# Half-width column tiles in the filter stage, a normalisation moved from ScalarE to VectorE, and an attention product on four tiles

## The chip, the cores and the metric

The kernel runs on one Trainium2 chip, on its 8 NeuronCores, each of which takes one image of the batch; the cores do not exchange anything. The time is that of the device in microseconds for the slowest core. A core has TensorE (PE; its weight loads are listed apart as PEld), VectorE (DVE), ScalarE (ACT), GpSimd (POOL) and a queue for transfers, SyncE (SP). They run side by side and wait for each other through semaphores. Matrix products go to PSUM, a memory of eight banks per core; everything else lies in SBUF.

## The reference

Per core, x is 512 channels by 128 x 128. Group normalisation, 32 groups, runs before each of two layers, and each layer's result is added to x.

```
# layer 0, attention of one head of 64 channels, S = 128*128 positions
A = Wa x + ba;  Bm = Wb x + bb;  V = Wv x + bv
G = einsum('ms,ns->mn', A, softmax(Bm, over s))
Z = G @ softmax(V, over n)              # x = x + Z

# layer 1, on the group-normalised x, per channel
y = upsample by 2 in both directions with a 12-tap filter (128 x 128 becomes 266 x 266) * 4
y = clip(leaky_relu(y + bias, 0.2) * sqrt(2), -256, 256)
y = filter with 12 taps in both directions, keep every second # x = x + y
```

## The kernel before

A core treats its 512 channels in four units of 128, each two stages long. In the **attention stage** a block is four columns of the image (512 positions). A first pass over 32 blocks multiplies with Wb, takes exponentials and transposes, and `sum_block` adds the products for the matrix G; it multiplies 64-column weights into partitions 0 to 63 and 64 to 127 of PSUM for the two heads. A second pass over 32 blocks (`values`) multiplies a block with Wv, and `z` multiplies the exponentials `ev_` (in the profile `p`) with `gaug`, the matrix G of both heads on the diagonal of a 128-row array, with a column of ones each. `subtract_max` (from `tspr`) and `v_t` (from `xb` and `bv_row`) stand behind it in TensorE's order.

In the **filter stage** the 128 channels go in 16 batches of 8 images. An image is 128 x 128; up-sampled, 266 x 266, that is twice 128 rows and a remainder of REM = 10. Both directions of both filters are matrix products with banded matrices. Data that passed through ScalarE and VectorE or GpSimd as a high and a low float16 part need three products (`mm3`), or, where two halves are packed, four of 138 columns (`mm4`). The steps of an image are:

- `up_rows`: three products of 266 columns from `xn_2` to bank 6. ScalarE copies them out twice: `t1_whole` (profile: pt) in float32, `t1_high` (profile: t) in float16; GpSimd makes the low part (`t1_low`). The transfers of `swap_rows` pack the halves.
- `up_columns`: eight products of 138 columns, `up_a` and `up_b`, to two banks; ScalarE applies bias and slope into `yb`, VectorE clips it.
- `down_rows`: four float32 products of `yb` with `dn_t`, 64 and 69 columns wide, each of which the hardware does in two passes; every second image also the remainder rows' six small products `dr`.
- `down_columns`: per batch 48 products of `z1` with `dn`, then the addition to xh (`add_out`).
- The remainder rows and columns of the 8 images are gathered by GpSimd (`keep_rows` into `t1r`, `keep_columns` into `yc`) and multiplied once a batch as 80 rows (RR = IMG * REM).

The code is written out; each engine runs its own list in program order, and that order is set by the `batch` function of each engine. In TensorE's, image i has first `up_columns` of image i, then `down_rows` of image i - 2 with the three products of `up_rows` for the next batch's image i between its four. `norm`, `xn_high` and `norm_low` make the normalised input of batch j + 2: ScalarE computes it in float32 (`xn`, L685) and in float16 (`xn_2`, L690) in halves of four images, in images 0, 2, 4 and 6; GpSimd subtracts the two. `means`, `keep_busy` and `first_rows` are the products for the statistics, products whose result nobody reads, and the first batch's up rows.

Of the kernel before, what the change touches and what calls it, by code (L numbers as in the profile page):

```python
# [10 lines left out]
P = 128  # L11
# [22 lines left out]
RR = IMG * REM  # L34
# [14 lines left out]
def attention_then_filters(nc, x, WaT, ba, WbT, bb_, WvT, bv, bias, fup, fdn, out):  # L49
# [8 lines left out]
    with ctx:  # L58
# [6 lines left out]
        def sem(name):  # L65
# [65 lines left out]
        yr_2 = [t[0:RR, :, :].rearrange("p a b -> p (a b)").bitcast(fp16).rearrange("p (t u) -> p t u", t=2) for t in xb_]  # L131
        zs_ = [t[:, :].rearrange("p (w h m) -> p w h m", w=WB, h=HPU) for t in pt_]
# [13 lines left out]
        t1r = sb("t1r", [P, 2, 2, REM, IMG], fp16)  # L146
        yb = sb("yb", [P, YRING, 2, UP])
        yc = sb("yc", [P, 2, 2, 2, REM, IMG], fp16)
        yr = sb("yr", [RR, 2, UP])
        yrb = (tspr[0][0:RR, :, :, :].rearrange("p w h m -> p (w h m)").bitcast(fp32)[:, 0:2 * REM * IMG]  # L150
               .rearrange("p (t q i) -> p t q i", t=2, q=REM))
# [19 lines left out]
        z_ps = [ps[:, i:i + 2, :].rearrange("p b (w n) -> p (b w) n", w=2) for i in (2, 4)]  # L171
# [253 lines left out]
        def _(pool):  # L425
# [6 lines left out]
            nc.gpsimd.memset(bv_row4[:], 0.0)  # L432
            nc.gpsimd.memset(ones_row[:], 0.0)
# [53 lines left out]
            def keep_columns(g, i, par):  # L487

                if i % 2:
                    pool.wait_ge(s_yc, IMG * g + i + 1)  # L490
                    high, low = (yc[:, par, t, :, :, i - 1:i + 1].rearrange("p c q i -> p i c q") for t in range(2))
# [39 lines left out]
            def keep_rows(g, par, half):  # L531
                pool.wait_ge(s_t1, IMG * g + (half + 1) * HALF)
                i = slice(half * HALF, (half + 1) * HALF)
                for t in range(2):
                    last = nc.gpsimd.tensor_copy(t1r[:, par, t, :, i], t1[:, par, t, i, 2 * P:UP].rearrange("p i q -> p q i"))  # L535
# [63 lines left out]
        def _(act):  # L599
# [65 lines left out]
            def filters(u, more):  # L665
# [16 lines left out]
                def norm(j, gr, h):  # L682
                    c = slice(h * HALF, (h + 1) * HALF)
                    act.wait_ge(s_xn, 2 * (NBAT * u + j - 1) + h + 1)
                    act.activation(xn[:, c, :], xh[:, bass.ds(j * IMG + h * HALF, HALF), :], ACT.Identity,  # L685
                                   scale=r1[:, gr:gr + 1], bias=nmr1[:, gr:gr + 1]).then_inc(s_xs, 1)

# [104 lines left out]
        def _(dve):  # L792
# [216 lines left out]
            def filters(u, more):  # L1009
# [117 lines left out]
                def batch(j, par, before, after):  # L1127
                    g = NBAT * u + j
                    for i in range(IMG):
# [21 lines left out]
                        if before(1) and i in (3, 7):  # L1151
                            add_out(g - 1, j - 1, i // 4, o_ps)
# [390 lines left out]
```

## Time and profile before

| | us |
|---|---|
| median of 3 runs | 1820.86 |
| lowest and highest | 1820.84, 1895.95 |
| the profiled execution, its time | 1821.46 |
| its span on the slowest core (core 0) | 1819.7 |
| spans of the eight cores | 1803.3 to 1819.7 |
| granted TensorE clock, mean of the cores | 0.988 to 0.996 |

The profile is of one execution on core 0. In its rows, PE and PEld times include the time an instruction is in the pipeline, so that the pace of a group is read from one start to the next and not from the mean duration. An x behind a row counts instructions; a float32 product counts twice. The highest of the three runs is a disturbed one and takes part in no comparison.

### The profile page before, as it was taken

The numbers are of one execution on the slowest core, as the hardware profiler recorded it, in microseconds if no ns is written. First come the engines' busy times: TensorE is split into PE (matmuls) and PEld (weight loads), VectorE is DVE, ScalarE is ACT, GpSimd is POOL, SyncE is SP. The second block draws the span as 40 slices with busy tenths as digits, with TensorE's granted clock in tenths as the row PEclk, the third lists the DMA queues.
The fourth block names the chain that finished last, engine by engine and source line by source line (L and its number), as shares of the span: only waits on it lengthen the run. The fifth ranks groups of instructions, "written<-read, shape, count | busy, mean of one in ns | idle before, by whom it ended". The sixth has DMA issues, their size and how long they took to land.

```text
span 1819.7 us, 53837 instructions; the slowest of 8 cores (1803.3 to 1819.7 us)
## 1 busy us (share of the span) xinstructions
PE 1663.5 (91%) x20800; PEld 1430.4 (79%) x20844; DVE 1263.3 (69%) x3092; ACT 1561.2 (86%) x3137; POOL 1245.0 (68%) x2155
## 2 busy tenths in 40 slices
PE   0699989999999989999999998999999998999998
PEld 0356689999956669999975667999996566899998
DVE  5796766666688676676679767766668967666654
ACT  0598889999888979999979897999988897999995
POOL 3256778888645768888845666878864566888884
PEclk9999999999999999999999999999999999999998
DMA  8500016555510004555540001555552000233332
GB/s 250 155 1 1 24 46 149 152 141 151 142 48 1 2 24 109 140 154 154 151 118 2 1 2 53 145 130 154 154 133 82 2 1 1 48 89 85 75 86 74
DMA packets 250930, 156.08 MB, mean 86 GB/s; under 512 B 10932, under 2 KB 242356, under 8 KB 250676
## 3 DMA queue, kind: packets, MB, share of 16 engines
q1 hardware_dynamic: 249280, 152.22, 32.2%
q8 instruction: 167, 2.74, 0.6%
q14 instruction: 87, 0.71, 0.2%
q10 hardware_dynamic: 1396, 0.41, 0.1%
HBM read 71.71 MB, written 33.55 MB: 58 GB/s over the span
## 4 chain that ended last, share of the span: by engine, by line
PE 60%; ACT 16%; DMA 7%; issue 6%; POOL 5%; SPq 4%; DVE 3%; POOLq 0%; DVEq 0%; ACTq 0%
PE ps L1203 56%; DMA p<-t 6%; PE ps L1258 4%; ACT t L636 3%; ACT yb L713 3%; ACT pt L676 2%; POOL t L529 2%; SPq L318 2%; ACT t L680 2%; ACT xb L641 2%; ACT tspr L645 1%; POOL t1r L535 1%; SPq L315 1%; ACT xn L690 1%; POOL xn L516 1%
## 5 line engine op out<-in xcount | busy, mean ns | idle before, releaser
L1203 PE MATMUL ps<-dn_t,yb 128*128 128x64 f32 (+1 forms) x4096 | 628.9, 257 | 0.0
L1203 PEld LDWEIGHTS ps<-dn_t,yb 128*128 128x128 f32 x4096 | 587.7, 192 | 1.9 <-issue 1.4
L1203 PE MATMUL ps<-up,xn 128*128 128x266 f16 x1536 | 409.5, 278 | 9.1 <-DVE xn L1083 5.8
L529 POOL TENSOR_TENSOR t<-pt,t 128x266 f16<-128x266 f32 x480 | 327.3, 682 | 125.7 <-ACT t L680 120.6
L713 ACT ACTIVATE yb<-ps,bias_b 128x532 f32<-128x532 f32 x512 | 363.3, 710 | 32.7 <-PE ps L1203 25.6
L286 DVE TENSOR_SCALAR yb<-yb 128x532 f32<-128x532 f32 x512 | 249.4, 487 | 162.2 <-ACT yb L713 160.8
L482 POOL TENSOR_TENSOR xh<-xh,pt 128x512 f32<-128x512 f32 x124 | 205.1, 1656 | 102.1 <-DVE pt L946 102.1
L1203 PE MATMUL ps<-up_a,t 128*128 128x138 f16 x1920 | 254.5, 223 | 17.1 <-DMA p<-t 16.8
L1203 PE MATMUL ps<-up_b,p 128*128 128x138 f16 x1920 | 254.3, 223 | 0.0
L472 POOL COPY xn<-xh 128x448 f32<-128x448 f32 x128 | 123.0, 961 | 189.7 <-PE ps L1203 134.1
L1203 PEld LDWEIGHTS ps<-up,xn 128*128 128x128 f16 x1536 | 221.8, 145 | 14.4 <-DVE xn L1083 6.9
L1094 DVE TENSOR_TENSOR z<-ps,z 128x512 f16<-128x512 f32 x256 | 175.6, 686 | 64.8 <-ACT z L695 59.2
L676 ACT ACTIVATE pt<-ps 128x266 f32<-128x266 f32 x480 | 189.7, 395 | 35.3 <-PE ps L1203 28.3
L680 ACT ACTIVATE t<-ps 128x266 f16<-128x266 f32 x512 | 198.2, 392 | 0.0
L1203 PEld LDWEIGHTS ps<-gaug,p 128*128 128x128 f32 x1024 | 133.2, 190 | 62.7 <-issue 40.6
L695 ACT ACTIVATE z<-ps 128x512 f16<-128x512 f32 x256 | 154.8, 605 | 16.1 <-PE ps L1203 16.1
L516 POOL TENSOR_TENSOR xn<-xn 128x256 f16<-128x256 f32 x240 | 165.3, 700 | 0.0
L1203 PEld LDWEIGHTS ps<-up_a,t 128*128 128x128 f16 x1920 | 143.2, 98 | 19.8 <-issue 17.5
L1203 PEld LDWEIGHTS ps<-up_b,p 128*128 128x128 f16 x1920 | 153.0, 97 | 0.0
L636 ACT ACTIVATE t<-xc,sc 128x512 f32<-128x512 f32 x128 | 150.0, 1172 | 0.0
L1203 PEld LDWEIGHTS ps<-xn,pt 128*64 128x64 f32 x2048 | 70.5, 138 | 98.6 <-issue 88.4
L493 POOL CAST yc<-yb 128x40 f16<-128x40 f32 x256 | 102.5, 400 | 61.4 <-DVE yb L286 61.4
(175 smaller groups left out, 3758.9 us busy)
## 6 DMA issues: line engine op xcount, KB each, us to landing
xc<-in_x SPq DMA_DIRECT2D x64, 512.0 KB, 5.3
xh<-in_x SPq DMA_DIRECT2D x60, 512.0 KB, 6.3
p<-t SPq DMA_DIRECT2D x240, 128.0 KB, 2.5
out<-xh SPq DMA_DIRECT2D x60, 512.0 KB, 3.9
t<-t SPq DMA_DIRECT2D x120, 128.0 KB, 2.5
xn<-in_x SPq DMA_DIRECT2D x8, 512.0 KB, 6.8
xh<-in_x SPq DMA_DIRECT2D x8, 256.0 KB, 4.0
out<-xh SPq DMA_DIRECT2D x8, 256.0 KB, 2.6
```

Source lines behind the costliest of these rows:

```text
L286: return nc.vector.tensor_scalar(v, v, CLAMP, -CLAMP, ALU.min, ALU.max)
L472: nc.gpsimd.tensor_copy(xhb[par][:, :, 0:P - LATE], xh_wc[:, bass.ts(k, WB), 0:P - LATE])
L482: nc.gpsimd.tensor_tensor(xv, xv, zs_[par][:].rearrange("p w h m -> p w (h m)"), ALU.add).then_inc(s_x1, 1)
L516: return nc.gpsimd.tensor_tensor(xn_2[:, par, 1, c, :], xn[:, c, :], xn_2[:, par, 0, c, :], ALU.subtract)
L529: nc.gpsimd.tensor_tensor(t1[:, par, 1, i, :], t1w[i % 2], t1[:, par, 0, i, :], ALU.subtract).then_inc(s_t1, 1)
L636: act.activation(xcb[r].rearrange("p (w h) -> p w h", w=WB), xc_wh[:, bass.ts(k, WB), :], ACT.Identity, bias=nm0).then_inc(s_xv, 1)
L676: act.activation(t1w[i % 2], ps[:, bank, 0:UP], ACT.Copy).then_inc(s_tw, 1)
L680: act.activation(t1[:, par, 0, i, :], ps[:, bank, 0:UP], ACT.Copy).then_inc(s_th, 1)
L695: act.activation(z1[:, p // 2, 0, p % 2 * 2:p % 2 * 2 + 2, :, :].rearrange("p r c h -> p (r c h)"), dz_ps[p % 2], ACT.Copy).then_inc(s_zh, 1)
L713: act.activation(yb[:, i % YRING, :, :], y_ps[i % 2], ACT.Prelu, alpha=SLOPE, bias=bias_b[:, bass.ds(c0 + i, 1)]).then_inc(s_y, 1)
L1094: nc.vector.tensor_tensor(lo, dz_ps[p % 2], hi, ALU.subtract).then_inc(s_z1, 1)
L1203: return nc.tensor.matmul(o, l, r, start=start, stop=stop, skip_group_check=share)
```

## The change

Every product of the filter stage is issued as two: columns 0 to 63 of the weights into partitions 0 to 63 of PSUM, and columns 64 to 127 into partitions 64 to 127 (`mm2`), with the same moving data. So that the remainder's products can be halved too, they are padded from 80 to 128 rows (REMP = 16 for REM = 10). The product `z` of the second attention pass becomes sixteen products per block instead of four: for each of the four columns, both halves of the output rows and both heads, each with 64 rows, 64 weight columns and 65 moving columns; the two heads now write to different banks. In batches from the third of a unit on, the float32 normalisation is done by VectorE (`norm_next`, in images 0 and 4) and ScalarE keeps the float16 one (in images 2 and 6).

```diff
-RR = IMG * REM
+REMP = 16
+RR = IMG * REMP
...
+        HALVES = [slice(0, HEAD), slice(HEAD, P)]
...
-        z_ps = [ps[:, i:i + 2, :].rearrange("p b (w n) -> p (b w) n", w=2) for i in (2, 4)]
+        z_ps = [ps[:, i:i + 2, 0:WB * (HEAD + 1)].rearrange("p h (w n) -> p w h n", w=WB) for i in (2, 4)]
...
-                nc.gpsimd.tensor_tensor(yrb[:, par, :, :], v[:, 2 * P:UP].unsqueeze(2).to_broadcast([RR, REM, IMG]),
-                                        own[:].unsqueeze(1).to_broadcast([RR, REM, IMG]), ALU.mult).then_inc(s_yrc, 1)
+                nc.gpsimd.tensor_tensor(yrb[:, par, :, :], v[:, 2 * P:2 * P + REMP].unsqueeze(2).to_broadcast([RR, REMP, IMG]),
+                                        own[:].unsqueeze(1).to_broadcast([RR, REMP, IMG]), ALU.mult).then_inc(s_yrc, 1)
...
-                        when = (4, 5, 6, 7) if first else (0, 2, 4, 6)
+                        when = (5, 7) if first else (2, 6)
...
-                            h, high = divmod(when.index(i), 2)
-                            if high:
-                                xn_high(j + 2, par, 1, h)
-                            else:
-                                norm(j + 2, 1, h)
+                            xn_high(j + 2, par, 1, when.index(i))
...
+                def norm_next(j, h):
+                    c = slice(h * HALF, (h + 1) * HALF)
+                    dve.wait_ge(s_xn, 2 * (NBAT * u + j - 1) + h + 1)
+                    nc.vector.tensor_scalar(xn[:, c, :], xh[:, bass.ds(j * IMG + h * HALF, HALF), :], r1[:, 1:2],
+                                            nmr1[:, 1:2], ALU.mult, ALU.add).then_inc(s_xs, 1)
...
                         clip_image(g, i)
+                        when = (4, 6) if first else (0, 4)
+                        if i in when and after(2):
+                            norm_next(j + 2, when.index(i))
...
+            def mm2(o, l, r, start):
+
+                for t in (slice(0, HEAD), slice(HEAD, P)):
+                    last = mm(o[t], l[:, t], r, start, True, share=True)
+                return last
...
-                mm(o, lh, rh, first, True, share=True)
-                mm(o, lh, rl, False, True, share=True)
-                return mm(o, ll, rh, False, True, share=True)
+                mm2(o, lh, rh, first)
+                mm2(o, lh, rl, False)
+                return mm2(o, ll, rh, False)
...
-                        last = mm(z_ps[par][:, w, 0:HPU * (HEAD + 1)], ev_[par][:, w * H:(w + 1) * H],
-                                  gaug[:].rearrange("p h m -> p (h m)"), True)
+                        for q, rows in enumerate(HALVES):
+                            for h, d in enumerate(HALVES):
+                                last = mm(z_ps[par][rows, w, h, :], ev_[par][d, w * H + q * HEAD:w * H + (q + 1) * HEAD],
+                                          gaug[d, h, :], w == 0, True, share=True)
```

`mm4`, `down_rows`, `up_rows`, `means`, `keep_busy` and the remainder's products call `mm2` in the same way, and t1r, yc and yr are set to zero once at the start.

TensorE's order for one image of the filter stage with its down rows (dn_t), up rows (up,xn) and remainder rows (dr), before:

```order
1480 L1203 MATMUL ps<-up_a,t 128x138 x2
1481 L1203 MATMUL ps<-up_b,p 128x138 x2
1482 L1203 MATMUL ps<-up_a,t 128x138 x2
1483 L1203 MATMUL ps<-up_b,p 128x138 x2
1484 L1203 MATMUL ps<-dn_t,yb 128x64
1485 L1203 MATMUL ps<-up,xn 128x266
1486 L1203 MATMUL ps<-dn_t,yb 128x69
1487 L1203 MATMUL ps<-up,xn 128x266
1488 L1203 MATMUL ps<-dn_t,yb 128x64
1489 L1203 MATMUL ps<-up,xn 128x266
1490 L1203 MATMUL ps<-dn_t,yb 128x69
1491 L1203 MATMUL ps<-dr,xb 128x2x5 x6
```

The same place of the changed kernel, on TensorE:

```order
1480 L1206 MATMUL ps<-up_a,t 64x138 x4
1481 L1206 MATMUL ps<-up_b,p 64x138 x4
1482 L1206 MATMUL ps<-up_a,t 64x138 x4
1483 L1206 MATMUL ps<-up_b,p 64x138 x4
1484 L1206 MATMUL ps<-dn_t,yb 64x64 x2
1485 L1206 MATMUL ps<-up,xn 64x266 x2
1486 L1206 MATMUL ps<-dn_t,yb 64x69 x2
1487 L1206 MATMUL ps<-up,xn 64x266 x2
1488 L1206 MATMUL ps<-dn_t,yb 64x64 x2
1489 L1206 MATMUL ps<-up,xn 64x266 x2
1490 L1206 MATMUL ps<-dn_t,yb 64x69 x2
1491 L1206 MATMUL ps<-dr,xb 64x2x5 x12
```

Nothing changed places; each product stands twice with 64 output rows, its two halves one behind the other.

ScalarE's order in images 4 to 6 of a filter batch (yb is the slope step, pt and t the two copies, z the down rows' high part, v a square root), before:

```order
283 L685 ACTIVATE xn<-xh,nmr,r 128x512
284 L713 ACTIVATE yb<-ps,bias_b 128x532
285 L676 ACTIVATE pt<-ps 128x266
286 L680 ACTIVATE t<-ps 128x266
287 L695 ACTIVATE z<-ps 128x512
288 L713 ACTIVATE yb<-ps,bias_b 128x532
289 L676 ACTIVATE pt<-ps 128x266
290 L680 ACTIVATE t<-ps 128x266
291 L668 ACTIVATE v<-v,sc 128x1
292 L690 ACTIVATE xn<-xh,nmr,r 128x512
```

The same place of the changed kernel, on ScalarE:

```order
280 L712 ACTIVATE yb<-ps,bias_b 128x532
281 L681 ACTIVATE pt<-ps 128x266
282 L685 ACTIVATE t<-ps 128x266
283 L694 ACTIVATE z<-ps 128x512
284 L712 ACTIVATE yb<-ps,bias_b 128x532
285 L681 ACTIVATE pt<-ps 128x266
286 L685 ACTIVATE t<-ps 128x266
287 L673 ACTIVATE v<-v,sc 128x1
288 L689 ACTIVATE xn<-xh,nmr,r 128x512
```

The float32 step (L685 before) is gone from this list. On VectorE of the changed kernel it stands in images 0 and 4 of a batch (L1076), behind a clip (L288):

```order
538 L1046 TENSOR_SCALAR nm<-ps 128x2
539 L1094 TENSOR_TENSOR z<-ps,z 128x512
540 L288 TENSOR_SCALAR yb<-yb 128x532
541 L1076 TENSOR_SCALAR xn<-xh,r,nmr 128x512
542 L1053 TENSOR_SCALAR v<-nm 128x1
543 L288 TENSOR_SCALAR yb<-yb 128x532
```

The next image's clip now follows behind that step.

## Rows read from the trace of the kernel before

**Rows 1.** The page: busy time, share of the span and instructions by engine

```profile
PE 1663.5 (91%) x20800; PEld 1430.4 (79%) x20844; DVE 1263.3 (69%) x3092; ACT 1561.2 (86%) x3137; POOL 1245.0 (68%) x2155
```

**Rows 2.** Busy time by engine (x instructions), granted clock, DMA share, GB/s, filter stage

```profile
360.00:440.00 80.00, 78.61 (x1216) 78.01 (x1213) 54.76 (x118) 77.37 (x174) 67.69 (x135) 1.00 0.58 149
```

**Rows 3.** Groups by line, same window, TensorE: busy us, mean ns, idle before

```profile
L1203 PE MATMUL ps<-up,t1r 128*80 128x266 f16 x15 | 2.5, 277 | 1.1 <-POOL t1r L535 1.1
```

**Rows 4.** Order of time, TensorE, one image: start us, duration us

```profile
368.26 0.38 PE L1203 MATMUL ps<-dn_t,yb 128*128 128x64 f32 x2
368.48 0.28 PE L1203 MATMUL ps<-up,xn 128*128 128x266 f16 x1
368.59 0.34 PE L1203 MATMUL ps<-dn_t,yb 128*128 128x69 f32 x2
...
369.05 0.28 PE L1203 MATMUL ps<-up,xn 128*128 128x266 f16 x1
...
369.33 0.30 PE L1203 MATMUL ps<-dr,xb 80*128 80x10 f16 x6
369.49 0.28 PE L1203 MATMUL ps<-up_a,t 128*128 128x138 f16 x2
```

**Rows 5.** Order of time, TensorE: down columns (dn,z), remainder columns (dn,yc)

```profile
367.32 0.54 PE L1203 MATMUL ps<-dn,z 128*128 128x64 f16 x12
367.69 0.23 PE L1203 MATMUL ps<-dr,zr 80*128 80x20 f16 x3
...
373.56 0.40 PE L1203 MATMUL ps<-dn,yc 128*80 128x64 f16 x6
373.79 0.28 PE L1203 MATMUL ps<-dn_rs,tspr 80*80 80x5 f32 x2
```

**Rows 6.** Order of time, ScalarE, from one image to the next

```profile
380.17 0.81 ACT L685 ACTIVATE xn<-xh,nmr,r 128x512 f32<-128x512 f32 x1
380.87 0.70 ACT L713 ACTIVATE yb<-ps,bias_b 128x532 f32<-128x532 f32 x1
381.54 0.39 ACT L676 ACTIVATE pt<-ps 128x266 f32<-128x266 f32 x1
381.83 0.39 ACT L680 ACTIVATE t<-ps 128x266 f16<-128x266 f32 x1
```

**Rows 7.** sum_block, first attention pass: order of time, then the page's group

```profile
100.57 0.59 PE L1203 MATMUL ps<-t,wbs 128*128 128x512 f32 x1
101.09 0.69 PE L1203 MATMUL ps<-xn,pt 128*64 128x64 f32 x16
101.77 0.66 PE L1258 MATMUL ps<-ident,p 128*128 128x128 f32 x4
...
101.09 0.55 PEld L1203 LDWEIGHTS ps<-xn,pt 128*64 128x64 f32 x16 [0.76 <-issue]
101.77 0.31 PEld L1258 LDWEIGHTS ps<-ident,p 128*128 128x128 f32 x3
...
L1203 PEld LDWEIGHTS ps<-xn,pt 128*64 128x64 f32 x2048 | 70.5, 138 | 98.6 <-issue 88.4
```

**Rows 8.** Second attention pass: order of time, then groups from 150 to 205 us

```profile
177.87 0.59 PE L1203 MATMUL ps<-t,wvs 128*128 128x512 f32 x1
178.30 1.06 PE L1203 MATMUL ps<-gaug,p 128*128 128x130 f32 x8
179.19 0.39 PE L1203 MATMUL ps<-nident,tspr 128*128 128x128 bf16 x4
...
L654 ACT ACTIVATE p<-ps,bv_col 128x512 f32<-128x512 f32 x20 | 13.7, 687 | 4.9 <-PE ps L1203 4.9
```

**Rows 9.** Groups by line, VectorE, from 228 to 245 us: a unit's first batch

```profile
L1076 DVE TENSOR_SCALAR xn<-xh,nm,r 128x512 f32<-128x512 f32 x2 | 1.1, 544 | 0.2 <-DVE nmr L1108 0.2
```

**Rows 10.** What TensorE waited for, 240 to 470 us: total us, times, longest

```profile
PE ps L1203 <- DMA p<-t: 4.1, 4, 1.7
```

**Rows 11.** DMA queue: packets, MB, share of 16 engines

```profile
q8 instruction: 167, 2.74, 0.6%
```

More of the change, by code:

```diff
@@ L145, in attention_then_filters @@
         t1 = sb("t1", [P, 2, 2, IMG, UP], fp16)
-        t1r = sb("t1r", [P, 2, 2, REM, IMG], fp16)
+        t1r = sb("t1r", [P, 2, 2, REMP, IMG], fp16)
         yb = sb("yb", [P, YRING, 2, UP])
[L148 to L151, printed above, removed]
+        yc = sb("yc", [P, 2, 2, 2, REMP, IMG], fp16)
+        yr = sb("yr", [RR, 2, 2 * P + REMP])
+        yrb = (tspr[0][0:RR, :, :, :].rearrange("p w h m -> p (w h m)").bitcast(fp32)
+               .rearrange("p (t q i) -> p t q i", t=2, q=REMP))
         z1 = sb("z1", [P, 2, 2, HALF, 2, H], fp16)
@@ L432, in _ @@
             nc.gpsimd.memset(bv_row4[:], 0.0)
+            nc.gpsimd.memset(t1r[:], 0.0)
+            nc.gpsimd.memset(yc[:], 0.0)
+            nc.gpsimd.memset(yr[:], 0.0)
             nc.gpsimd.memset(ones_row[:], 0.0)
@@ L490, in keep_columns @@
                     pool.wait_ge(s_yc, IMG * g + i + 1)
-                    high, low = (yc[:, par, t, :, :, i - 1:i + 1].rearrange("p c q i -> p i c q") for t in range(2))
+                    high, low = (yc[:, par, t, :, 0:REM, i - 1:i + 1].rearrange("p c q i -> p i c q") for t in range(2))
                     whole = yb[:, (i - 1) % YRING:i % YRING + 1, :, 2 * P:UP]
@@ L534, in keep_rows @@
                 for t in range(2):
-                    last = nc.gpsimd.tensor_copy(t1r[:, par, t, :, i], t1[:, par, t, i, 2 * P:UP].rearrange("p i q -> p q i"))
+                    last = nc.gpsimd.tensor_copy(t1r[:, par, t, 0:REM, i], t1[:, par, t, i, 2 * P:UP].rearrange("p i q -> p q i"))
                 last.then_inc(s_tq, 1)
@@ L1124, in clip_remainder @@
                     dve.wait_ge(s_yr, g + 1)
-                    clip(yr[:, par, :]).then_inc(s_yrl, 1)
+                    clip(yr[:, par, 0:UP]).then_inc(s_yrl, 1)
                 def batch(j, par, before, after):
@@ L1328, in means @@
                     if early:
[L1329 to L1330 removed]
+                        mm2(o, avg_a[:], mva[:, slot, :], True)
+                    mm2(o, avg_b[:], mvh[:, slot, :], not early).then_inc(s_gn1p, 1)
                 if u == 0:
@@ L1388, in down_rows @@
                         o = bank[:, (2 * r + c) * H:(2 * r + c + 1) * H]
-                        mm(o[:, 0:DA], yb[:, i % YRING, 0, v], dn_t[:, DB - DA:DB], r == 0 and c == 0, True, share=True)
+                        mm2(o[:, 0:DA], yb[:, i % YRING, 0, v], dn_t[:, DB - DA:DB], r == 0 and c == 0)
                         next(rows, None)
-                        mm(o[:, DB0:H], yb[:, i % YRING, 1, v], dn_t[:], False, True, share=True)
+                        mm2(o[:, DB0:H], yb[:, i % YRING, 1, v], dn_t[:], False)
                         next(rows, None)
```

38 lines of the change are left out of this document (15 added, 23 removed).

## The prediction

> **What bounds the kernel now.** I read the profiled execution first: a span of 1819.7 us, and 1821.46 us as its time, 0.6 us from the median of 1820.86. TensorE is busy for 91% of the span and ScalarE for 86% [rows 1]. An average over stages says little, so I took a window of the filter stage that no start or end touches, 360 to 440 us. There TensorE is busy for 78.6 us of 80, ScalarE for 77.4, GpSimd for 67.7, VectorE for 54.8, at a granted clock of 1.00, the 2.4 GHz level [rows 2]. The product from t1r (the remainder rows) runs three times a batch and 15 times in that window, so a batch of eight images takes 16.0 us there [rows 3]. Sixty of the 64 batches run in this form, about 960 of 1820 us. TensorE's only regular gap there is a wait for GpSimd's t1r, 1.1 us in the window [rows 3]; waits for the swapped rows' DMA are 4.1 us in a unit [rows 10]. So TensorE sets the pace, with ScalarE 0.25 us per batch behind it.
>
> The time order of one image shows why TensorE takes so long [rows 4]. Four down products (float32, two passes each) and three up-row products (266 columns) stand between 368.26 and 369.33: 1.07 us. An up-row product and a down product together take 0.285 us (368.48 to 369.05 is two such groups). An up-row product streams its 266 columns in 0.11 us (368.48 to 368.59), so the two passes that follow cost 0.17 us though they stream only 64 or 69 columns: they wait for a float32 load of 128 weight columns, not for data.
>
> **What two column tiles cost.** The attention stage has such products already: sum_block multiplies 128x64 weights into either half of the array. Its 16 loads take 0.55 us, of which the last one's own duration is 0.14 (the group's mean, 138 ns), so seven steps take 0.41 us: 58 ns for two loads, one per half [rows 7]. The two halves therefore run side by side, and a step of float32, 64 columns, costs 58 ns for both.
>
> Down products. Eight full-width passes with the three up-row products take 1.07 us. On two tiles: 8 steps of 0.058 = 0.47, and three streams of 0.113, which both tiles do at once, = 0.34; sum 0.81 us. That is 0.26 us less per image, 2.1 us per batch, if the tiles stay side by side when float32 and float16 products alternate.
>
> The other float16 products. up_columns streams 138 columns per product, 0.06 us, and its loads hide under that: 0. Down-column products (12 in 0.37 us, 31 ns each [rows 5]) stream 64 or 69 columns; the remainder's small products take 27 ns each (six between 369.33 and 369.49 [rows 4]). No row has a float16 load of 64 columns. Nearest is one of 80 columns, six passes from 373.56 to 373.79, 39 ns each [rows 5]; 39 x 64/80 = 31 ns. Above it lies the float32 step of 58 ns, below it the 27 ns of today. I take 31: nothing for 48 down-column products, +0.1 us a batch for the 24 small ones of remainder rows, nothing else. At 58 ns each it would be +2.3 us a batch. The remainder products grow from 80 to 128 rows, which costs TensorE no time, since time goes with columns streamed.
>
> "TensorEngine Tiling (Array Packing)" of the Trainium skill, under Feature Incompatibilities, says that column tiling excludes the fast weight load, and "TensorE: Matmul & The Clock Gate", under LDWEIGHTS, puts a load at columns over 1.2 GHz. By that a 64-column load is estimated at 53 ns, which would make the sum that of the second rival below; the 80-column row, 39 ns where the same rule gives 67, speaks against it.
>
> TensorE per batch is then 15.7 (busy, 78.6/5) - 2.1 + 0.1 = 13.7 us.
>
> **Normalisation by VectorE.** ScalarE loses two activations per batch, each 0.70 us from its start to the next start (380.17 to 380.87 [rows 6]): 77.4/5 - 1.4 = 14.1 us per batch. VectorE gains two; it already does the same step for a unit's first batch in 544 ns [rows 9], +1.1 us a batch: 11.0 + 1.1 = 12.1. Behind its wait for GpSimd's earlier halves of xn stand the next clip and with it the down rows; that half was read a batch or half a batch earlier, so I cost the wait at nothing (0.5 us per batch if GpSimd lags). GpSimd keeps its work (67.7/5 = 13.5) and the padded own-columns product grows from 80 to 128 elements: 13.7.
>
> **The new pace.** ScalarE 14.1, TensorE 13.7, GpSimd 13.7. The chain between two images also holds: an up-row product must be read twice by ScalarE before the next may be written. From the first up-row stream to the last one's end is 0.11 + 2 x 0.23 + 0.17 of pipeline = 0.74 us, then pt and t cost 0.29 + 0.39 [rows 6], 1.42 us together, against 14.1/8 = 1.76: it does not bind. Today the period is 0.3 above the busiest engine's 15.7. With three engines within 0.4 of each other and unequal images (those with the 0.70 activation, those with down columns) I allow 0.4: **14.5 us** per batch. 60 x (16.0 - 14.5) = **90 us** saved. Ends for this term: 13.9 with no friction (126 us), 15.1 with GpSimd late for t1r as now and more so (54 us).
>
> **The second attention product.** It is eight passes now, 178.30 to 179.19, 0.89 us; a block takes 55/20 = 2.75 us, in which ScalarE waits 4.9/20 = 0.25 us for TensorE [rows 8]. Afterwards it is 32 passes on four tiles. If all four run side by side, eight steps of 0.058 = 0.47 us. But TensorE changes between whole array and tiles around it. The price is in sum_block [rows 7]: the product before starts at 100.57 and would be followed at +0.43 (177.87 to 178.30 [rows 8]), 101.00; the tiled loads begin at 101.09 and need 0.05: 0.14 lost. The last of the eight steps begins seven steps later, at 101.55, and a product could follow at 101.61; the next one's load and matmul are both recorded at 101.77, so 0.16 and another 0.05 for a load that nothing hides: 0.21. So 0.47 + 0.35 = 0.82, a gain of 0.07 per block; 128 blocks, half of them held by ScalarE: -4 us. Ends: -32 us if the change of tiles falls into waits and all of ScalarE's 0.25 comes back (128 x 0.25), and above nothing by the third rival. "TensorEngine Tiling (Array Packing)", Key Properties, says that a change of tiling mode drains the engine; by the gap of 0.35 us in sum_block the trace agrees. The filter stage changes mode only at its ends (five times in each of three units, 15 x 0.35 = +5 us), so "wholly on two tiles" pays this price there alone.
>
> Sum against the profiled execution: 1821.5 - 90 - 4 + 5 = 1732; the median of the runs is 0.6 lower: **1731 us**, 5% faster.
>
> **Rivals.** *TensorE cannot be fed* (slower). The filter stage's 1216 matmuls and 1213 loads in 80 us [rows 2] are one instruction per 33 ns; afterwards twice as many must come in less time. Each is fetched by queue 8, 167 packets for 2.74 MB [rows 11], beside data that keep the DMA engines 58% busy. The stage is slower than before when instructions come less often than every 80,000/4858 = 16.5 ns. Fastest stretches now: six small products in 0.16 us, 13 ns per instruction, but only for 12 instructions. At 18 ns a batch is 17.5 us: 60 x 1.5 = +90, 1911 us. Against it: sum_block issues 32 instructions in its eight steps of 0.058 us (15 ns each), and there the loads are what it waits for.
> *Small float16 products at 58 ns*: TensorE 13.7 + 2.2 = 15.9 per batch, the ScalarE saving is hidden behind it: 60 x 0.1 = 6 saved, about 1816 us, no change.
> *The four tiles go two by two*: 16 steps of 0.058 + 0.35 = 1.28 instead of 0.89 us per block; between 0.14 (the rest in ScalarE's 0.25) and 0.39 us on the path, 128 x = +18 to +50: 1753 to 1785 us.
> *A floor of 13 ns per instruction*: a pair of products then takes 50 ns where it took 27 to 31: 48 x 0.02 + 30 x 0.023 = +1.5 us a batch, TensorE 15.2: 60 x 0.8 = 48 saved, 1773 us.
> *Tiles do not run side by side in float16*: every stream doubles, slower by hundreds of us. Only float32 shows them side by side; I give this 2%.
>
> **Chances.** Forecast 0.62 (its own range 1690 to 1768), four tiles two by two 0.10, floor 0.07, small products 0.10, starved 0.09, serial 0.02. A measurement of this kernel tells about 2% from no change: below 1784 faster, above 1857 slower. Faster 0.62 + 0.10 + 0.07 = 0.79, same 0.10, slower 0.11. Leaving out the starved and the serial case and most of the small-product case, the range is 1680 to 1800.
>
> **What will show it.** Two dn_t steps and the up-row product between them at 0.23 us (right) or 0.28 (no overlap); 48 down-column pairs at 31 ns each or 50 to 60; idle time of TensorE's loads put down to issue (starved); the z product at 0.8 us or 1.3 to the next product; ScalarE near its full share and TensorE with gaps behind ScalarE or t1r; t1r products every 14.5 us. The prediction is wrong if GpSimd, slowed by VectorE's added passes over the same memory, cannot keep under 14.5, or if DMA waits for swapped rows grow with the pace.

## Result, and the profile after

The changed kernel takes 1901.01 us (median of 4 runs, 1900.11 to 1908.31), the kernel before 1820.85 in the same job. The ratio is 1.0448, 95% interval [1.0421, 1.0475]: 4.5% slower, where 1731 us was forecast. The time lies beside the 1911 us of the rival "TensorE cannot be fed". Here and below, ratios compare undisturbed runs only, so the highest time given for a kernel can be that of a run in which a die's clock was lower.

The first lines are those of the page, to be laid beside [rows 1] and [rows 11], then the page's line on the chain of waits:

```profile
PE 1580.7 (83%) x39484; PEld 1287.5 (68%) x39484; DVE 1329.3 (70%) x3204; ACT 1494.9 (79%) x3025; POOL 1275.5 (67%) x2158
q8 instruction: 312, 5.11, 1.1%
PE 54%; ACT 15%; issue 13%; POOL 6%; DVE 4%; SPq 4%; DMA 4%; POOLq 0%; DVEq 0%; ACTq 0%
```

Every engine now has a smaller share of the span than before, or gains one point (VectorE, 69 to 70%, with more work). So no engine has become the bound. TensorE has 39,484 products instead of 20,800, and queue 8 fetches 312 packets of instructions instead of 167. "Issue" is 13% of the chain; it is time in which the engine waits for nothing the profile shows.

The stage itself, by windows (us, busy time of each engine with its number of instructions, granted clock, DMA share, GB/s). The first answers to [rows 2], the second lies in the second unit's filter stage, the third in the last unit's:

```profile
360.00:440.00 80.00, 65.11 (x2057) 62.60 (x2052) 51.88 (x109) 61.75 (x141) 58.64 (x115) 0.96 0.49 124
710.00:930.00 220.00, 178.57 (x5613) 171.95 (x5610) 145.00 (x306) 169.94 (x388) 165.73 (x321) 0.97 0.47 119
1650.00:1870.00 220.00, 199.18 (x6646) 192.67 (x6646) 150.97 (x307) 193.50 (x445) 192.47 (x372) 1.00 0.35 84
```

Where TensorE was busy for 78.6 us of 80, it is now busy for 65.1. What ended the idle time, in the second of these windows (total us, times, longest):

```profile
PEld ps L1206 <- issue: 45.4, 44, 2.8
PE ps L1206 <- issue: 32.5, 23, 2.6
ACT yb L712 <- PE ps L1206: 29.0, 25, 2.4
```

11,223 instructions in 220 us are one per 19.6 ns. The weight loads, which come first, waited 44 times in them: once per 255 instructions, for 1.03 us on average. ScalarE's wait for TensorE is a consequence of this. In the same window of the kernel before, the loads waited for issue 13 times, 8.7 us together, and the products had no such wait of their own:

```profile
PEld ps L1203 <- issue: 8.7, 13, 2.3
```

The gaps show that the instructions come in portions. TensorE's products in order of time, five rows of one stretch ahead of which it stood idle (start, duration, and in brackets the idle time and what ended it):

```profile
366.96 0.25 PE L1206 MATMUL ps<-up_b,p 128*64 128x138 f16 x2 [0.38 <-issue]
...
371.56 0.30 PE L1206 MATMUL ps<-dr,xb 128*64 128x10 f16 x9 [1.13 <-issue]
...
376.56 0.31 PE L1206 MATMUL ps<-up_a,t 128*64 128x138 f16 x3 [1.00 <-issue]
...
380.51 0.25 PE L1206 MATMUL ps<-up_a,t 128*64 128x138 f16 x2 [0.19 <-issue]
...
387.05 0.22 PE L1206 MATMUL ps<-dn_t,yb 128*64 128x69 f32 x1 [1.80 <-issue]
```

And windows over four stretches between such gaps:

```profile
366.96:370.25 3.29, 3.29 (x125) 3.29 (x126) 2.63 (x6) 2.88 (x6) 2.77 (x6) 1.00 0.63 135
371.56:375.32 3.76, 3.67 (x124) 3.56 (x125) 1.17 (x4) 2.75 (x6) 2.54 (x7) 1.00 0.60 168
376.56:380.09 3.53, 3.53 (x126) 3.53 (x127) 1.62 (x3) 2.81 (x7) 2.19 (x5) 1.00 0.36 70
387.05:391.70 4.65, 4.65 (x126) 4.65 (x127) 0.90 (x3) 2.42 (x6) 1.89 (x4) 0.63 0.67 211
```

Each holds 249 to 253 recorded products and loads, whatever they are; with the semaphore instructions, which these rows don't count, that is near 256. The bytes say the same: 5.11 MB in 312 packets are 16.4 KB each, and 78,968 products and loads over 312 are 253. TensorE runs such a portion in 3.3 to 3.8 us (13 to 15 ns per instruction), and then stands until the next one has come. The fourth row has something further: after the gap of 1.80 us the granted clock was 0.63 for a stretch, a mixture of the levels of 1.2 and 2.4 GHz, and the portion took 4.65 us. Not every gap has this after it: behind one of 2.28 us (788.39 to 790.67) the clock stayed at 1.00. The window of 80 us has 0.96 where the kernel before had 1.00.

While it is fed, TensorE does what was forecast. One image in order of time, to be laid beside [rows 4]:

```profile
369.42 0.30 PE L1206 MATMUL ps<-dn_t,yb 128*64 128x64 f32 x4
369.53 0.30 PE L1206 MATMUL ps<-up,xn 128*64 128x266 f16 x2
369.64 0.31 PE L1206 MATMUL ps<-dn_t,yb 128*64 128x69 f32 x4
369.76 0.30 PE L1206 MATMUL ps<-up,xn 128*64 128x266 f16 x2
369.88 0.30 PE L1206 MATMUL ps<-dn_t,yb 128*64 128x64 f32 x4
369.99 0.31 PE L1206 MATMUL ps<-up,xn 128*64 128x266 f16 x2
370.11 0.31 PE L1206 MATMUL ps<-dn_t,yb 128*64 128x69 f32 x4
370.23 0.20 PE L1206 MATMUL ps<-dr,xb 128*64 128x10 f16 x3
```

From 369.42 to 370.23 are 0.81 us, where it was 1.07 before; a down and an up-row product together take 0.23. The down-column products, beside [rows 5]:

```profile
368.07 0.96 PE L1206 MATMUL ps<-dn,z 128*64 128x64 f16 x48
368.84 0.27 PE L1206 MATMUL ps<-dr,zr 128*64 128x20 f16 x6
```

24 pairs in 0.77 us are 32 ns a pair. Rows of one unit's second attention pass, the product z beside [rows 8]:

```profile
193.60 1.08 PE L1206 MATMUL ps<-t,wvs 128*128 128x512 f32 x2
194.60 0.70 PE L1206 MATMUL ps<-gaug,p 64*64 64x65 f32 x32
195.23 0.40 PE L1206 MATMUL ps<-nident,tspr 128*128 128x128 bf16 x4
```

The pace of the whole stage reads best from the product of t1r, which runs once a batch: from its first to its last start in a unit are 15 batches. The kernel before and the changed one, units two and four each (engine op, count: duration min/median/max in ns, first and last start):

```profile
L1203 PE MATMUL ps<-up,t1r x48: 274/278/428, 675.9 to 921.4; 128*80 128x266 f16 x48
```

```profile
L1206 PE MATMUL ps<-up,t1r x96: 273/276/301, 707.9 to 982.4; 128*64 128x266 f16 x96
L1206 PE MATMUL ps<-up,t1r x96: 273/277/301, 1634.9 to 1874.6; 128*64 128x266 f16 x96
```

Over the four units the fifteen batches take 278.1, 274.5, 271.4 and 239.7 us: 18.5, 18.3, 18.1 and 16.0 us per batch. Together that is 1063.7 us against 977.2 before: +86.5 us, where the total grew by 80. The second attention pass gives some back (its z products span 82.3 us of a unit instead of 85.1, 11 us in four units). The last unit is the odd one: it has no next unit whose input must be loaded, its DMA share is 0.35 instead of 0.47, and its pace is that of the kernel before. The loads still wait there, 37 times and 23.8 us in the window 1650 to 1870: 0.46 us per 256 instructions. That made the data traffic the first suspect.

### The profile page after: what moved, and what is told of

Its sections match the earlier page's. It is cut to its first block, busy times and chain, and to the rows that moved or that the text cites. A ratio compares the mean times of both kernels' runs of the same rounds, so it can differ in the third digit from the quotient of the medians.

```text
span 1899.5 us, 91136 instructions; the slowest of 8 cores (1863.5 to 1899.5 us)
## 1 busy us (share of the span) xinstructions
PE 1580.7 (83%) x39484; PEld 1287.5 (68%) x39484; DVE 1329.3 (70%) x3204; ACT 1494.9 (79%) x3025; POOL 1275.5 (67%) x2158
## 3 DMA queue, kind: packets, MB, share of 16 engines
q1 hardware_dynamic: 249280, 152.22, 30.9%
q8 instruction: 312, 5.11, 1.1%
## 4 chain that ended last, share of the span: by engine, by line
PE 54%; ACT 15%; issue 13%; POOL 6%; DVE 4%; SPq 4%; DMA 4%; POOLq 0%; DVEq 0%; ACTq 0%
PE ps L1206 50%; PE ps L1267 4%; DMA p<-t 3%; ACT t L641 3%; ACT yb L712 3%; POOL t L534 2%; SPq L320 2%; ACT pt L681 2%; ACT t L685 2%; ACT xb L646 2%; ACT tspr L650 2%; POOL t1r L540 1%; SPq L317 1%; POOL xn L521 1%; ACT xn L689 1%
## 5 line engine op out<-in xcount | busy, mean ns | idle before, releaser
L1206 PE MATMUL ps<-dn_t,yb 128*64 128x64 f32 (+1 forms) x8192 | 528.5, 225 | 32.5 <-issue 32.3
L1206 PEld LDWEIGHTS ps<-dn_t,yb 128*64 128x64 f32 x8192 | 478.4, 140 | 36.5 <-issue 36.4
L1206 PE MATMUL ps<-up,xn 128*64 128x266 f16 x3072 | 391.4, 283 | 30.0 <-issue 17.1
L288 DVE TENSOR_SCALAR yb<-yb 128x532 f32<-128x532 f32 x512 | 262.8, 513 | 215.3 <-ACT yb L712 213.6
L1206 PE MATMUL ps<-up_a,t 128*64 128x138 f16 x3840 | 279.2, 228 | 25.8 <-issue 14.1
L1206 PE MATMUL ps<-up_b,p 128*64 128x138 f16 x3840 | 278.8, 227 | 18.8 <-issue 18.6
L1206 PEld LDWEIGHTS ps<-up,xn 128*64 128x64 f16 x3072 | 211.4, 112 | 43.8 <-issue 27.6
L1206 PEld LDWEIGHTS ps<-up_b,p 128*64 128x64 f16 x3840 | 197.7, 112 | 19.3 <-issue 19.1
L1206 PEld LDWEIGHTS ps<-up_a,t 128*64 128x64 f16 x3840 | 187.4, 113 | 30.8 <-issue 28.0
L685 ACT ACTIVATE t<-ps 128x266 f16<-128x266 f32 x512 | 202.0, 399 | 0.2 <-PE ps L1206 0.2
L1206 PE MATMUL ps<-dn,z 128*64 128x64 f16 (+1 forms) x6144 | 145.3, 198 | 48.4 <-issue 39.9
L1206 PEld LDWEIGHTS ps<-dn,z 128*64 128x64 f16 x6144 | 130.8, 114 | 55.9 <-issue 54.4
```

Source lines behind the costliest of these rows:

```text
L288: return nc.vector.tensor_scalar(v, v, CLAMP, -CLAMP, ALU.min, ALU.max)
L685: act.activation(t1[:, par, 0, i, :], ps[:, bank, 0:UP], ACT.Copy).then_inc(s_th, 1)
L1206: return nc.tensor.matmul(o, l, r, start=start, stop=stop, skip_group_check=share)
```

## Experiments

Each was measured beside the kernel before on the same chip; "after" is the changed kernel. Differences to after are between jobs; the medians of the kernel before lay between 1817.38 and 1821.02 us in all of them. The first three split the change.

**z_alone**: the kernel before with the product z on four tiles.

```diff
-                        last = mm(z_ps[par][:, w, 0:HPU * (HEAD + 1)], ev_[par][:, w * H:(w + 1) * H],
+                        for q, rows in enumerate(HALVES):
+                            for h, d in enumerate(HALVES):
+                                last = mm(z_ps[par][rows, w, h, :], ev_[par][d, w * H + q * HEAD:w * H + (q + 1) * HEAD],
```

> The kernel before with one part of the change: the second attention product on four tiles, filter stage as before. Theory (the filter stage of the changed kernel is held up by the fetching of twice as many TensorE instructions; the products themselves cost what was predicted): the filter stage stays at 16.0 to 16.3 us per batch, the second attention pass gets shorter, since in the changed kernel a z block takes 0.72 us to the next product instead of 0.89; 4 to 15 us saved in all, 1806 to 1817 us. Rival (changing between tilings is what made the changed kernel slow): slower than before, 1830 us or more.

1818.08 us (1810.95 to 1828.04), ratio 0.9999 [0.997, 1.0028]. That is 1 us above the range expected. Four tiles do no harm, but the gain expected is not seen in the total either: 2.8 us in each of four units (a unit's z products span 82.3 us instead of 85.1 in three units of this run's trace) would be 0.6%, outside the interval. In that trace the sixty batches took 985 us instead of 977, at a mean granted clock of 0.969 instead of 0.991. Where the gain went is not shown.

**norm_alone**: the kernel before with the float32 normalisation on VectorE.

```diff
-                        when = (4, 5, 6, 7) if first else (0, 2, 4, 6)      # ScalarE
+                        when = (5, 7) if first else (2, 6)
+                        if i in when and after(2):                          # VectorE, when = (0, 4)
+                            norm_next(j + 2, when.index(i))
```

> The kernel before with one part of the change: the float32 normalisation by VectorE. Theory: TensorE sets the filter stage's pace and ScalarE was hidden just behind it, so 0 to 0.3 us per batch, 1802 to 1821 us. Rival (VectorE's added passes delay the clip and GpSimd, and this made the changed kernel slow): batches above 17 us, 1880 us or more.

1820.55 us, ratio 1.0001 [0.9969, 1.0034]: no difference. The window that answers to [rows 2]:

```profile
360.00:440.00 80.00, 78.06 (x1204) 77.49 (x1201) 58.43 (x127) 72.19 (x163) 69.86 (x135) 1.00 0.58 149
```

ScalarE went from 77.4 to 72.2 us and TensorE stayed at 78.1. The work taken from ScalarE lies behind TensorE.

**tiles_alone**: `mm2` and the padding, without the other two parts.

```diff
+            def mm2(o, l, r, start):
+                for t in (slice(0, HEAD), slice(HEAD, P)):
+                    last = mm(o[t], l[:, t], r, start, True, share=True)
```

> The kernel before with one part of the change: the filter stage on two column tiles, product z and normalisation as before. Theory: the whole loss is here, since here the instructions double: 1895 to 1925 us, with TensorE idle every 256 of its instructions in the first three units and batches of 17.5 to 18.5 us there, about 16 us in the last unit. Rivals (normalisation or z are to blame): within 2% of before or faster.

1913.26 us (1906.17 to 1923.03), ratio 1.0516 [1.0447, 1.0584]. The whole loss comes with the column tiles of the filter stage and the padding. Its t1r product starts at 705.6 and 981.5 in the second unit, 18.4 us per batch, and in the last one at 1642.2 and 1884.1, 16.1.

Three kernels then took away data traffic and kept TensorE's instructions as they are. **after_thin_loads** and the control **before_thin_loads** transfer, in all but the first unit's input, an eighth or less of each piece. Data that are not transferred keep old values, so that the output of every kernel here with "thin" in its name is another one than the reference's:

```diff
-                sp.dma_start(xc[:, bass.ts(piece, n)], x_ch[u, :, bass.ts(piece, n)]).then_inc(loaded, 16)
+                n2 = n if u == 0 else 16
+                c = slice(piece * n, piece * n + n2)
+                sp.dma_start(xc[:, c], x_ch[u, :, c]).then_inc(loaded, 16)
...
-                sp.dma_start(xh[:, bass.ts(j, IMG), :], x_row[u, :, bass.ts(j, IMG), :]).then_inc(s_xh[par], 16)
+                n2 = IMG if u == 0 else 1
+                c = slice(j * IMG, j * IMG + n2)
+                sp.dma_start(xh[:, c, :], x_row[u, :, c, :]).then_inc(s_xh[par], 16)
```

> The changed kernel in which, from the second unit on, a load of x brings only one image of eight, or one sixty-fourth of a piece of the statistics' copy; the rest of the buffer keeps old values, so the output is another one. All instructions and waits of the engines stay. Theory (instruction fetches wait behind data in the DMA engines): the first three units' batches fall from 17.5 to 18.5 us to the last unit's 16.0, because the last unit has no such loads anyway: 45 batches x 2 = 80 to 105 us less than the changed kernel, 1795 to 1825 us. Rival 1 (a fixed limit on how fast TensorE gets or decodes instructions, whatever the DMA engines do): no change, 1890 us or more. Rival 2 (tiled products are slow in themselves): no change either.

> The kernel before with the same thin loads of x from the second unit on (one image of eight, one sixty-fourth of a piece; the output is another one). It is the control for the changed kernel with thin loads. Theory: with one TensorE instruction per 33 ns fetches are early enough, so the data traffic costs little: the first three units' batches go from 16.3 to 16.0 us, 10 to 20 us in all, 1800 to 1812 us. Rival (the thin loads help any kernel, by shorter waits for data): as much as in the changed kernel, 85 us less, about 1735 us.

after_thin_loads: 1816.71 us (ratio 0.9973 [0.9948, 0.9999]), 84 us less than after. before_thin_loads: 1807.82 us (ratio 0.9939 [0.9918, 0.9961]), 11 us less than before by the ratio. The same bytes are worth more than seven times as much to the tiled kernel. Its engines have the same instructions; only the traffic beside them is gone. The kernel before gains from it too: its batches go from 16.3 us (mean of the four units) to 16.0.

**after_thin_all** also stores an eighth of each output piece:

```diff
-                        sp.dma_start(out_row[u, :, bass.ts(j - 1, IMG), :], xh[:, bass.ts(j - 1, IMG), :]).then_inc(s_st[1 - par], 16)
+                        c = slice((j - 1) * IMG, (j - 1) * IMG + 1)
+                        sp.dma_start(out_row[u, :, c, :], xh[:, c, :]).then_inc(s_st[1 - par], 16)
```

> The changed kernel with thin loads and also thin stores (one image of eight is stored, the output is another one); only the swap of up rows keeps its full traffic. Theory: what was left of the fetch waits in the last unit and with thin loads (16.0 to 16.4 us per batch) shrinks with the traffic, to 14.8 to 15.6 us per batch, near the forecast of 14.5 for engines that are fed: 45 to 85 us less than the 1817 of thin loads, 1730 to 1772 us. Rival (16.0 us is what the tiled stage takes by its own products and ScalarE): 1805 us or more.

1773.83 us (ratio 0.9748 [0.972, 0.9777]), 2 us above the range expected: 15.7 us per batch.

**before_pieces** was to fetch more without tiles: the kernel before with its up-row streams cut into four and its up-column streams into two.

```diff
+            def pieces(o, l, r, start, k):
+                n = r.shape[-1]
+                cuts = [n * i // k for i in range(k + 1)]
+                for c0, c1 in zip(cuts, cuts[1:]):
+                    last = mm(o[:, c0:c1], l, r[:, c0:c1], start and c0 == 0, True, share=True)
```

> The kernel before, untiled, with more instructions for the same work: each up-row product in four pieces of its 266 columns, each up-column product in two pieces of its 138. 17 more products per image, 59% more instructions in a batch. A piece adds some 3 ns to the stream, 0.4 us per batch or about 24 us in all. Theory (number of instructions against the fetch): 22 ns per instruction, 256 of them in 5.5 us, so fetches come late where there is traffic: first three units' batches above the last unit's by 0.6 us or more (0.35 today), with waits at every 256th instruction; 1850 to 1890 us. Rival (something in column tiling itself stalls): the two differ by 0.35 as before, about 1845 us, no such waits.

1954.95 us (ratio 1.0742 [1.0714, 1.0769]), a miss for both theories. Its window and one group in order of time:

```profile
360.00:440.00 80.00, 80.00 (x1640) 79.93 (x1638) 48.03 (x101) 67.50 (x150) 57.15 (x115) 1.00 0.48 124
```

```profile
400.68 0.41 PE L1203 MATMUL ps<-dn_t,yb 128*128 128x64 f32 x2
400.93 0.29 PE L1203 MATMUL ps<-up,xn 128*128 128x66 f16 x4
401.06 0.41 PE L1203 MATMUL ps<-dn_t,yb 128*128 128x69 f32 x2
```

TensorE's products are busy throughout this window: none waited for a fetch. A group of a down product and an up-row product takes 0.38 us (400.68 to 401.06) where it took 0.285, and the starts fit this reading: the float32 load of 128 columns began with the 266-column stream (both at 368.48 in the kernel before) and lay under it, and now it begins with the last piece of 66 columns (both at 401.02) and sticks out. So the loss is of another kind than that of the change, and my price for a piece was wrong. As a test of whether many instructions without tiles starve TensorE it settles nothing; the packet times below do. The window is still of use: 3278 instructions in 80 us are 24.4 ns each, 256 in 6.2 us, and at a DMA share of 0.48 that was slow enough for the products never to stand still. In 3.3 to 3.8 us it is not.

**after_thin_xc** and **after_thin_xh** thin one of the two input transfers each, to ask whether bytes or the kind of transfer matter (4 KB of one partition in a row against rows of 512 bytes).

```diff
+                n2 = n if u == 0 else 16      # after_thin_xc: this one alone
...
+                n2 = IMG if u == 0 else 1     # after_thin_xh: this one alone
```

> The changed kernel with thin loads of xc alone from the second unit on (one sixty-fourth of a piece; the output is another one); xh is loaded in full. Thin loads of both took 85 us off. xc and xh are loaded with as many bytes (512 KB per transfer), xc in packets of up to 4 KB, xh in rows of 512 bytes. Theory a (a fetch waits behind bytes, whatever their packets): half of the 85 us each, 1850 to 1870 us. Theory b (it waits behind the many small packets): xc gives little, 1885 us or more, xh nearly all.

> The changed kernel with thin loads of xh alone from the second unit on (one image of eight; the output is another one); xc is loaded in full. Theory a: half of the 85 us, 1850 to 1870 us. Theory b: 1835 us or less.

1857.58 us (ratio 1.0218 [1.0189, 1.0247]) and 1836.01 us (ratio 1.0138 [1.0064, 1.0212]): 43 and 65 us less than after, the two together 84. The first lies in the range of theory a, the second between the two theories. The bytes taken away are not the same, since xc was thinned to a sixty-fourth and xh to an eighth: queue 1 moves 152.22 MB in after, 127.45 in after_thin_xc with as many packets, and 132.95 in after_thin_xh with 37,632 packets fewer. So 24.8 MB of long rows gave 43 us and 19.3 MB of short rows 65 us: per byte the short rows cost about twice as much. The second ratio has a wide interval (one of its four runs took 1855.65 us), so the factor is rough.

**after_thin_swaps** takes the last large traffic too: in all but the first, the three swap transfers move one image of four. **before_thin_swaps** is its control.

```diff
+                    m = HALF if n % NSWT == 0 else 1
-                        sp.dma_start(t1b[half][low, :, :], top[high, :, :]).then_inc(s_swt[half], 16)
+                        sp.dma_start(t1b[half][low, 0:m, :], top[high, 0:m, :]).then_inc(s_swt[half], 16)
```

> The changed kernel with thin loads and thin stores of one image of eight, and from each unit's third batch on a thin swap of up rows too (one image of four; the output is another one): little data traffic is left in the filter stage. With thin loads and stores alone a batch takes 15.5 to 15.9 us, of which 0.8 are waits for instructions. Theory 1 (a fetch is late only through data traffic): no such waits, 14.6 to 14.9 us per batch, 1715 to 1735 us, and the forecast of 14.5 for engines that are fed is about right. Theory 2 (a fetch takes long by itself, about as long as TensorE needs for 256 tiled instructions): the waits stay near 0.5 us per batch, 15.2 to 15.5 us, 1750 to 1770 us.

> The kernel before with the same thin loads, stores and swaps, as a control for what TensorE takes when all it needs is there. Both theories: 15.9 us per batch as with thin loads alone, since TensorE's products set the pace, 1800 to 1810 us. If it falls below 15.8, the traffic or the swaps cost the kernel before something too.

1753.66 us (ratio 0.9645 [0.962, 0.9669]) and 1806.97 us (ratio 0.9943 [0.9922, 0.9964]). The tiled kernel with almost no traffic is 3% faster than its control, not the 5% that was forecast for an engine that is fed. It takes 15.4 us per batch. Time and pace lie in the ranges of theory 2: some waiting is left, so a fetch takes long even by itself.

The series in one place: windows of the second unit's filter stage, 720 to 880 us, and the loads' wait for issue in them, one fence per kernel in this order: after, after_thin_xc, after_thin_xh, after_thin_loads, after_thin_all, after_thin_swaps.

```profile
720.00:880.00 160.00, 130.33 (x4169) 125.46 (x4164) 106.30 (x221) 124.79 (x283) 122.48 (x236) 0.97 0.50 127
PEld ps L1206 <- issue: 32.4, 33, 2.7
```

```profile
720.00:880.00 160.00, 131.08 (x4291) 125.86 (x4287) 110.59 (x229) 126.66 (x291) 125.98 (x243) 0.99 0.44 108
PEld ps L1208 <- issue: 31.2, 31, 2.1
```

```profile
720.00:880.00 160.00, 137.82 (x4579) 132.47 (x4573) 115.20 (x240) 134.06 (x306) 132.71 (x257) 1.00 0.45 117
PEld ps L1208 <- issue: 25.5, 34, 2.3
```

```profile
720.00:880.00 160.00, 140.58 (x4667) 135.51 (x4669) 115.83 (x245) 136.97 (x314) 135.30 (x260) 1.00 0.37 88
PEld ps L1210 <- issue: 23.9, 35, 1.7
```

```profile
720.00:880.00 160.00, 147.70 (x4935) 142.78 (x4929) 126.28 (x254) 145.22 (x332) 143.91 (x275) 1.00 0.28 63
PEld ps L1211 <- issue: 13.0, 23, 1.1
```

```profile
720.00:880.00 160.00, 150.43 (x5062) 145.65 (x5058) 128.17 (x255) 147.63 (x338) 147.74 (x284) 1.00 0.11 27
PEld ps L1212 <- issue: 8.9, 18, 1.3
```

Worked out from each pair:

| kernel | DMA share | wait per 256 instructions, us | ns per instruction, whole window | without the wait |
|---|---|---|---|---|
| after | 0.50 | 32.4 / 32.6 = 1.00 | 19.2 | 15.3 |
| after_thin_xc | 0.44 | 31.2 / 33.5 = 0.93 | 18.7 | 15.0 |
| after_thin_xh | 0.45 | 25.5 / 35.8 = 0.71 | 17.5 | 14.7 |
| after_thin_loads | 0.37 | 23.9 / 36.5 = 0.66 | 17.1 | 14.6 |
| after_thin_all | 0.28 | 13.0 / 38.5 = 0.34 | 16.2 | 14.9 |
| after_thin_swaps | 0.11 | 8.9 / 39.5 = 0.23 | 15.8 | 14.9 |

The wait at each boundary goes from 1.00 us to 0.23 with the DMA share, and what is left when it is taken off is 14.6 to 15.3 ns everywhere. The forecast's 14.5 us per batch, over the 953 instructions of a batch that the window shows (8333 in 160 us at 18.3 us per batch), is 15.2 ns. So the wait for instructions accounts for the difference between the forecast and the result in this stage. Its size follows the data traffic, but not the DMA share alone: after_thin_xc and after_thin_xh have almost the same share and 0.93 against 0.71 us.

The trace also has the time of every packet of queue 8. These are the ones that landed last before the five rows of gaps above (us):

| packet starts | lasts | lands | TensorE goes on at | after the landing | next packet starts, after TensorE goes on |
|---|---|---|---|---|---|
| 364.47 | 0.91 | 365.38 | 366.96 | 1.58 | 1.92 |
| 368.88 | 1.15 | 370.03 | 371.56 | 1.53 | 2.53 |
| 374.09 | 0.91 | 375.00 | 376.56 | 1.56 | 1.14 |
| 377.70 | 1.34 | 379.05 | 380.51 | 1.46 | 4.12 |
| 384.63 | 0.91 | 385.54 | 387.05 | 1.51 | 3.34 |

From 720 to 880 us of after, all 14 gaps over 0.9 us in the loads' work end 1.3 to 1.6 us behind the landing of such a packet; landings are 5 us apart there. Of the 105 such gaps between 240 and 1880 us, attention stages and ends of units included, four in five end 1.25 to 1.9 us behind one. The untiled kernel has a gap of this kind too: its longest one in that stretch, 2.26 us, ends at 723.81, 1.76 us behind a landing. So TensorE stands because a portion has not come, and not because something in column tiling stalls. The packet itself does not get longer with traffic (median 0.99 us in after, 1.06 in after_thin_swaps); what differs is when it starts. After those gaps the next packet started 2.4 us later on average (1.1 to 4.7), in after_thin_loads 1.5 us (1.0 to 3.1, 10 gaps). With no delay by traffic, an estimate from these rows is 1.1 + 1.0 + 1.5 = 3.6 us from one portion to the next, as long as TensorE needs to run one: hence the small wait that is left without traffic.

**z_and_norm**: the change without its column tiles in the filter stage, that is the edits of z_alone and norm_alone together.

> The kernel before with the two parts of the change that cost no instructions in the filter stage: z on four tiles and the normalisation by VectorE. Each alone was within 0.3% of before. Theory: TensorE still sets the filter's pace, and the second pass is 2.8 us shorter per unit: 1805 to 1818 us, no difference that 2% can tell. Rival (together they free a chain that neither frees alone): 1785 us or less.

1815.24 us (12 runs, 1808.97 to 1836.3), ratio 0.9978 [0.9961, 0.9995]. It is the fastest version with the reference's output, 0.2% better than before. With TensorE as bound as it was, freeing ScalarE brings nothing more.

## Why the prediction was wrong

*What bounds the kernel now* held: norm_alone took 5 us of 80 from ScalarE and changed nothing.

*What two column tiles cost* held. The image's products take 0.81 us as forecast, the down-column pairs 32 ns against 31. The rule of "TensorE: Matmul & The Clock Gate" of the Trainium skill, under LDWEIGHTS, by which a 64-column load is estimated at 53 ns, is not borne out by these pairs: two loads and two products pass in 32 ns.

*Normalisation by VectorE*: the direction was right, and no wait came of it. Its worth of 1.4 us to ScalarE could show only if TensorE got faster.

*The new pace* is **the step that failed**. It took the busiest of three engines, 14.1, and added 0.4 of friction; measured are 18.1 to 18.5 us per batch in three units and 16.0 in the last. The wait for instructions stood in this sum at nothing. The sum assumed that TensorE has its next instruction whenever it is free. It has not, once it uses 256 of them in 3.3 to 3.8 us beside transfers that keep half of the DMA time busy. Where that wait is small (after_thin_swaps, 922 us for the sixty batches) a batch takes 15.4 us, and less the wait that remains about the 14.5 of the forecast. So the estimate was good for an engine that is fed, and about 60 x (17.7 - 14.5) = 192 us were lost to feeding. A smaller point: the 16.0 us it starts from is the pace of one window; the four units of the kernel before average 16.3.

*The second attention product*: 0.63 us from its first pass to the next product (194.60 to 195.23), and ahead of it the two passes of the stream take 1.00 us instead of 2 x 0.43 [rows 8], so 0.14 for the change of tiles: 0.77 against 0.82 forecast. The pass gains 2.8 us a unit in the trace, 11 in all, against 4; in the total z_alone shows no difference within 0.3%, so this gain is shown for the pass and not for the kernel. The four tiles run side by side: 32 passes and their loads lie within the 0.63 us between 194.60 and 195.23.

*Mode changes at the ends*, +5 us: +80 in the total less 86.5 in the sixty batches plus 11 in the attention pass leaves +4.5 for all the rest. That is compatible with the forecast, but it is a small remainder of large numbers, and no run has tested it apart.

*The rival "TensorE cannot be fed"* was the right one, with a chance of 0.09. Its point of decision, 16.5 ns per instruction, was right as well: the last unit runs 13,292 instructions in 220 us, 16.6 ns each, and there a batch takes 16.0 us, as before. Its price was that of 18 ns; 1063.7/60 = 17.7 us per batch was measured where it said 17.5. What made me give it so little was the argument that sum_block issues 32 instructions at 15 ns. Thirty-two instructions are an eighth of a portion; the rate inside a portion says nothing of how fast portions come. What could have been used were [rows 11]: 2.74 MB in 167 packets, so 16.4 KB and some 250 instructions each. A portion lasted 8.4 us before (256 x 33 ns), and at the forecast pace of 14.5 us per batch it would last 3.9, beside the same transfers. Whether a fetch fits into 3.9 us was the question to ask, and the weight loads' 13 waits for issue in 220 us of the kernel before, up to 2.3 us long, were the sign that it was not a safe one. Of the other rivals, the floor of 13 ns is added up too low: 48 x 0.02 + 30 x 0.023 is 1.65 us and not 1.5, which makes its time some 9 us longer. The outcome does not hang on it.

**What stays open** is why a fetch starts late. The packet times show that it does, that the packet then takes about 1 us, and that TensorE goes on about 1.5 us after it has landed. They do not show what it waits for before it starts. The runs show that the wait follows the traffic, that bytes are not all of it (43 us for 24.8 MB of long rows, 65 us for 19.3 MB of short ones), and that 0.23 us per portion stays at a DMA share of 0.11.

## What to carry to other kernels

When an edit multiplies an engine's instructions, price their arrival as well as their execution: divide the fetch queue's instructions by its packets, and compare the time that one such portion will last with one that is known to be covered. Here, at 6.2 us per 256 instructions, the products of one window never stood still, and at about 3.5 us there was a wait at nearly every portion beside full traffic, of a length that the traffic sets. An engine that idles for "issue" at even intervals, with all other engines below their former shares, is probably short of instructions; whether its gaps end at a fixed time behind a packet of the instruction queue tells. The cure is fewer instructions or less traffic beside them, not faster ones.

## What the runs showed of the hardware

- Instructions of TensorE come in portions of about 256 (16.4 KB). In the tiled stage the loads waited 1.03 us on average at a boundary, up to 2.8 (710 to 930 us). A portion's packet took about 1 us, and TensorE went on 1.3 to 1.6 us after its landing.
- The same change of traffic, the input loads, gave 84 us to the kernel with 256 instructions in 3.3 to 3.8 us and 11 us to the one with 256 in 8.4 us.
- Two column tiles of float16 run side by side as float32 ones do: a 266-column pair takes no longer than one product did, and 24 pairs of 64-column products took 0.77 us. "TensorEngine Tiling (Array Packing)" of the Trainium skill, under Feature Incompatibilities, excludes the fast weight load there; with 32 ns for two loads and two products no cost of that is to be seen.
- After a gap of 1.80 us in TensorE's work the granted clock was 0.63 over the next 4.65 us; after one of 2.28 us it was 1.00 over the next 3.53. So a starved engine can pay twice: the window of 160 us after the change has 0.97, those of the thinned kernels 0.99 to 1.00.
- A float32 load of 128 columns is hidden by a stream of 266 columns and not by one of 66: cutting the stream in four made the group 0.38 us instead of 0.285.
